# Diagonal loads and zero fills as transfers of 64 partitions, and the fills issued after the first loads of C

**Profiler page.** One profiled execution on the slowest core, in us unless ns is written; L12 is line 12 of the kernel. 1 busy time (PEld: TensorE's weight loads), 2 busy tenths in 40 slices (PEclk: granted clock), 3 DMA queues, 4 the chain that ended last, 5 costly groups with the idle time before them and its releaser, 6 DMA issues.

```text
span 524.4 us, 8923 instructions
## 1 busy us (share of the span) xinstructions
PE 448.6 (86%) x3624; PEld 327.5 (62%) x3624; DVE 372.2 (71%) x399; ACT 294.9 (56%) x410; POOL 323.0 (62%) x155
## 2 busy tenths in 40 slices
PE   8886089859998959989998967989999756999986
PEld 5343076647776737657676845657677655877773
DVE  2665079966879967688579765967757833889891
ACT  3475054594684743876855533695866681556520
POOL 1010099756977827667787735657787634889880
PEclk9999579979999998989999887989999965999999
DMA  7411370000224250001033250001023324000101
GB/s 269 147 52 52 115 280 1 1 0 3 15 86 144 89 185 13 21 1 6 20 114 116 86 184 26 2 20 6 1 83 118 118 93 134 1 21 1 61 0 41
DMA packets 28152, 35.79 MB, mean 68 GB/s; under 512 B 14224, under 2 KB 16912, under 8 KB 28112
## 3 DMA queue, kind: packets, MB, share of 16 engines
q1 hardware_dynamic: 28112, 35.23, 20.6%
HBM read 30.80 MB, written 4.42 MB: 67 GB/s over the span
## 4 chain that ended last, share of the span: by engine, by line
PE 35%; SPq 15%; DMA 10%; DVE 9%; POOL 6%; ACT 6%; issue 4%; POOLq 0%; DVEq 0%; ACTq 0%
SPq L468 13%; PE dbu_ps L644 12%; DMA diag<-diag_dram 10%; PE y_ps L657 10%; POOL prod L504 6%; DVE h L876 5%; PE work_ps L601 3%; PE work_ps L572 3%; DVE u L839 2%; PE work_ps L582 2%; SPq L457 2%; PE work_ps L567 1%; PE dbu_ps L601 1%; ACT u L697 1%; ACT sz L701 1%
## 5 line engine op out<-in xcount | busy, mean ns | idle before, releaser
L504 POOL TENSOR_TENSOR prod<-h,c_rep 128x1024 f32<-128x1024 f32 x127 | 297.8, 2361 | 151.5 <-DMA c_rep<-c_dram 78.3
L876 DVE TENSOR_TENSOR_SCAN h<-d_a,dbu_ps 128x512 f32<-128x512 f32 x256 | 294.2, 1202 | 81.9 <-PE dbu_ps L644 59.8
L782 ACT ACTIVATE d_a<-dt,a_neg 128x512 f32<-128x512 f32 x256 | 179.4, 719 | 140.8 <-DVE h L876 140.3
L644 PE MATMUL dbu_ps<-diag,dtu_rows 64*128 64x128 f32 x2048 | 161.5, 299 | 37.6 <-DMA diag<-diag_dram 26.5
L644 PEld LDWEIGHTS dbu_ps<-diag,dtu_rows 64*128 64x128 f32 x2048 | 136.4, 201 | 89.6 <-issue 34.6
L657 PE MATMUL y_ps<-ident,prod 128*128 128x128 f32 x1024 | 145.9, 289 | 19.1 <-POOL prod L504 19.1
L657 PEld LDWEIGHTS y_ps<-ident,prod 128*128 128x128 f32 x1024 | 117.6, 146 | 46.0 <-POOL prod L504 21.7
L892 DVE TENSOR_TENSOR sz<-y_ps,sz 128x512 f32<-128x512 f32 x16 | 11.1, 691 | 29.2 <-PE y_ps L657 16.2
L567 PE MATMUL work_ps<-w_z,xn 128*128 128x512 f32 x60 | 30.3, 605 | 0.0
L839 DVE SCALAR_TENSOR_TENSOR u<-work_ps,vec,u 128x511 f32<-128x511 f32 (+2 forms) x36 | 26.5, 736 | 3.1 <-ACT u L732 2.7
L563 PE MATMUL work_ps<-xn,w_x 128*128 128x512 f32 x48 | 27.2, 650 | 0.0
(11 more groups left out here) (91 smaller groups left out, 273.9 us busy)
## 6 DMA issues: line engine op xcount, KB each, us to landing
c_rep<-c_dram SPq DMA_DIRECT2D x32, 512.0 KB, 16.4
diag<-diag_dram SPq DMA_DIRECT2D x24, 256.0 KB
x_sb<-in_x_rows SPq DMA_DIRECT2D x4, 512.0 KB, 4.3
xt_sb<-in_x_cols SPq DMA_DIRECT2D x4, 512.0 KB, 3.3
diag_dram<-diag SPq DMA_DIRECT2D x8, 256.0 KB
out_cols<-xt_sb SPq DMA_DIRECT2D x8, 256.0 KB, 2.1
diag<-in_ada_w SPq DMA_DIRECT2D x3, 512.0 KB, 6.2
w_x<-in_in_x_w SPq DMA_DIRECT2D x1, 512.0 KB, 6.7
```

The lines of the kernel that those rows point to most:

```text
L504: nc.gpsimd.tensor_tensor(prod[:, g % RP].rearrange("p n t -> p (n t)"), h[:, g % RH].rearrange("p n t -> p (n t)"), c_rep[:, j, :], ALU.m ...
L644: op = nc.tensor.matmul(bank[:, k * P:(k + 1) * P], lhsT=rows[lane, k, :], rhs=diag[lane, (b * SETS + j) % RS, k].rearrange("p t n -> p (t ...
L782: nc.scalar.activation(d_a[:, i % RA, :], dt[:, q % RT, :], ACT.Exp, scale=a_neg[:, a_col:a_col + 1]).then_inc(da_ready, 1)
L876: nc.vector.tensor_tensor_scan(h[:, g % RH, n, :], d_a[:, i % RA, :], dbu, 0.0, ALU.mult, ALU.add).then_inc(scan_done, 1)
```

**Timings so far.**

- measured time, median: 522.26 us
- profiled execution, its own time: 526.29 us
- its span: 524.4 us
- mean granted clock of TensorE: 0.928
- TensorE busy: 448.6 us (86%)
- VectorE busy: 372.2 us (71%)
- GpSimd busy: 323.0 us (62%)
- ScalarE busy: 294.9 us (56%)

**Reference program.**

```python
ada = silu(c) @ ada_w.T + ada_b;  shift, scale, gate = split(ada, 3)
xn = layernorm(x) * (1 + scale) + shift
x_in, z = split(xn @ in_proj_w.T)
u = silu(causal_depthwise_conv(x_in, 4 taps) + conv_b)
dt_r, B, C = split(u @ x_proj_w.T)
dt = softplus(dt_r @ dt_proj_w.T + dt_proj_b);  A = -exp(A_log)
for t in range(512):
    h = h * exp(dt[t] * A) + (dt[t] * u[t]) outer B[t]
    y[t] = sum_n(h * C[t])
out = x + gate * (((y + u * D) * silu(z)) @ out_proj_w.T)
```

**Modification.** Each fill of `diag_dram` and each load of `diag` was one transfer of 128 partitions whose DRAM side had the dimensions lane (2), row (64) and time (512). It becomes two transfers, one for each lane, whose DRAM side has the dimensions row (64) and time. The counts that are waited for double. The fills no longer stand ahead of SyncE's list: they stand in it at position 4, after the eight loads of C of batch 0 (position -1).

```diff
+        put(4, "sp", "zero")
         for b in range(BATCHES):
             for j in range(J):
                 put(-1 if b == 0 else (b * C - 1) * PASS + 2 * j + 5, "sp", "load_c", j, b)
...
-        def stored_diag(s):
-            return bass.AP(diag_dram.tensor, s * T, [[LANE_AT, LANES], [ROW, LR], [1, T]])
+        def stored_diag(s, r):
+            return bass.AP(diag_dram.tensor, r * LANE_AT + s * T, [[ROW, LR], [1, T]])
...
-            sp.wait_ge(diag_zero, 1)
-            for s in range(SETS):
-                sp.dma_start(stored_diag(s), diag[:, SETS].rearrange("p k t n -> p (k t n)")).then_inc(diag_zeroed, 16)
...
-                    sp.wait_ge(diag_zeroed, 16 * SETS)
+                    sp.wait_ge(diag_zeroed, 16 * LANES * SETS)
...
-                            sp.wait_ge(diag_loaded[i], 16 * loads_of(i, b))
+                            sp.wait_ge(diag_loaded[i], 16 * LANES * loads_of(i, b))
...
+                elif what[0] == "zero":
+                    sp.wait_ge(diag_zero, 1)
+                    for s in range(SETS):
+                        for r in range(LANES):
+                            zeros = diag[r * LR:(r + 1) * LR, SETS].rearrange("p k t n -> p (k t n)")
+                            sp.dma_start(stored_diag(s, r), zeros).then_inc(diag_zeroed, 16)
...
-                    sp.dma_start(diag[:, no % RS].rearrange("p k t n -> p (k t n)"), stored_diag(s)).then_inc(diag_loaded[no % RS], 16)
+                    for r in range(LANES):
+                        rows = diag[r * LR:(r + 1) * LR, no % RS].rearrange("p k t n -> p (k t n)")
+                        sp.dma_start(rows, stored_diag(s, r)).then_inc(diag_loaded[no % RS], 16)
...
-                        pe.wait_ge(diag_loaded[(b * SETS + j) % RS], 16 * loads_of((b * SETS + j) % RS, b) + 16)
+                        pe.wait_ge(diag_loaded[(b * SETS + j) % RS], 16 * LANES * (loads_of((b * SETS + j) % RS, b) + 1))
```

**After the run.** Change in run time: -9.0%.

The changed kernel takes 475.97 us (median of 4 runs, 473.48 to 479.0); the kernel before took 523.1 us (521.23 to 524.1, 4 runs) beside it. The ratio is 0.9105, 95% interval 0.9043 to 0.9168: faster by about 47 us. The profiled execution after has a span of 474.0 us, 50.4 less than before, and a mean granted clock of 0.971 against 0.928.

The account below looks back on a forecast made before the run. The prediction took the start (fills holding SyncE) and the batch boundaries (slow diagonal loads ahead of C) to bound the kernel: 522 - 20 - 22 = 480 us, range 467 to 497 at 8 in 10.

Parts of the forecast that it names:

- The start: Start: fills hold SyncE 31.52 us, delaying C; moving them behind the loads of C wins nearly all of 20.2 us idle.
- C would be there before the product could use it: Start: stores of C go out near 31, first load lands near 38, before the first product could run.
- The cause of the slow transfers: Fills and diagonal loads: outermost dimension 2 seems to use 2 of 16 engines, 52 GB/s, 5.0 us per 256 KB.
- The boundaries: Batch boundaries: faster issue saves about 0.65 us on 19 groups, 12 us at the second, 9 third, 3 first: 24.
- Taking some back for new waits: Batch boundaries: some of the 24 us comes back as other waits, leaving 20 to 22.
- More issues: Strongest way to no gain: 48 loads and 16 fills cost SyncE issues, boundaries grow 8 us each, 526 us; slower 0.02.

**Why the prediction was right.**

The forecast was 480 us; the measured time is 475.97 us, against 523.1 before. The main cause of the gain is that a transfer whose DRAM side has 2 as its outermost dimension runs on 2 of the 16 DMA engines (a DMA share, the mean busy share of the 16 engines, of 0.14 at 52 GB/s while fills ran alone). With one unsplit transfer of 128 partitions and a single row dimension of 128 the kernel took 476.26 us, the time of the whole change; with 4 blocks outermost the share was 0.26 at 102 GB/s. The Trainium skill, page "DMA: Bandwidth & Descriptors", section "Why a DMA increments its semaphore by 16 and not by 1", says that a DMA of SyncE uses the largest number of engines up to 16 that divides the slowest dimension of both sides. By that rule an outermost dimension of 2, 4 or 64 gets 2, 4 and 16 engines, and the traces agree: 0.14, 0.26, and 1.03 with the split fills and loads of C together.

- **The start, forecast at 20 us: right.** The fills held SyncE until 45.4 us. Behind them the two stores of C took 7.65 us to issue and 8.0 more to land, so the first load of C went out at 61.14. VectorE stood idle for 20.2 us, because only three buffers of h exist and the first product lacked C. With the fills alone moved behind the loads of C the kernel took 502.7 us, 21 us less, and C of batch 1 was stored 20.0 us earlier. The forecast that C would be there before the product could use it held too: the product at 42.08 waits for the scan.

- **The cause of the slow transfers: right.** The profile's slices with 0.1 of the DMA engines busy at 52 GB/s carried it, and 256 KB at that rate is the 5 us that a fill took.

- **The boundaries, forecast at 20 to 22 us: right in kind, but sized by a wrong picture.** With the loads alone split the kernel took 494.14 us, 28.5 us less than the 522.62 of the kernel before beside it, and the stores of C, which mark the same point of each batch in both traces, give 31.1 us. The forecast took 3, 12 and 9 us for the three boundaries; they gave 5.6, 9.7 and 15.8. It spread the loss over 19 groups at the second boundary, at 3.9 to 4.0 us a group against 3.2 to 3.3 in stretches that it called undisturbed, and gave no working for the third. The windows that it read 3.2 and 3.3 from lie from 130 to 205 us, which is the first boundary, where loads run too. And the traces show no such spread. Before, ten groups up to the first ones of the new batch took 35.0 us at the second boundary and 35.5 at the third, and the same groups take 35.5 and 36.0 us in the changed kernel: 3.5 to 3.6 us a group is that stage's own pace. The loss falls on the first groups of the new batch. At the third boundary ten groups there took 43.5 us, and 27.5 after. Four products in a row waited for C; before (start us, us, and at the end the wait):

```profile
420.23 2.36 POOL L504 TENSOR_TENSOR prod<-h,c_rep 128x1024 f32<-128x1024 f32 x1 [4.70 <-DMA c_rep<-c_dram]
428.27 2.36 POOL L504 TENSOR_TENSOR prod<-h,c_rep 128x1024 f32<-128x1024 f32 x1 [5.68 <-DMA c_rep<-c_dram]
435.28 2.35 POOL L504 TENSOR_TENSOR prod<-h,c_rep 128x1024 f32<-128x1024 f32 x1 [4.65 <-DMA c_rep<-c_dram]
442.47 14.02 POOL L504 TENSOR_TENSOR prod<-h,c_rep 128x1024 f32<-128x1024 f32 x6 [4.85 <-DMA c_rep<-c_dram]
```

- **TensorE's clock was low at the third boundary; the forecast had no term for it.** From the chain that ended last before, and a window over all engines (busy of PE, PEld, DVE, ACT, POOL, then the clock, DMA share and GB/s):

```profile
422.87 18.27 DMA diag<-diag_dram
441.19 2.08 PE dbu_ps L644 x16
...
448.04 1.09 PE dbu_ps L644 x16
```

```profile
415.00:445.00 30.00, 16.78 (x108) 14.38 (x106) 11.64 (x12) 15.06 (x17) 10.12 (x6) 0.63 0.37 121
```

The last load of `diag` took 18.27 us to land, the longest wait for a transfer on that chain. TensorE, short of work, was granted a clock of 0.63 from 415 to 445 us (busy 16.8 of 30 us), and the first sixteen matmuls behind that load took 2.08 us instead of 1.09. In the changed kernel the stretch from 365 to 395 us shows a clock of 1.00 and TensorE busy for 27.4 us. How much of the 15.8 us is the clock's was not measured apart.

- **Taking some back for new waits: not borne out.** The forecast cut 24 us at the boundaries to 20 to 22 for waits that would replace the old ones. Products do wait longer for the scan in the changed kernel (82.0 us in all instead of 65.1, 7.4 of it at the start), but what is left of the boundaries after all such waits, 28.5 to 31.1 us, is more than the 24; the cut made the miss larger.

- **What the forecast left open: the part of the move.** The start's gain was put down to the fills standing behind the loads of C. Moving them is enough, but it isn't needed: with all transfers split and the fills left in front, the kernel took 475.77 us, because the sixteen half fills are issued in 10.2 us and are out of SyncE's way six microseconds before C can be stored.

- **More issues: no cost that shows.** A pair of loads of `diag` takes SyncE 1.08 us in most rows where one took mostly 0.5 to 1.0, but a load of C behind it takes 0.33 us instead of 4 to 8.

**What to carry to other kernels.**

Look at the DMA share beside the GB/s in a stretch where one kind of transfer runs alone: a share near 2/16 or 4/16 says that the access pattern may have a small outermost dimension. Give both sides a large row dimension outermost, by splitting the transfer or by a layout whose rows merge; 64 and 128 rows did equally well here. A narrow transfer also holds up wide ones that the same engine issues behind it, so price it by everything that stands behind it in the queue. To price a stage, find the first instruction that needs the late data, and compare the groups from there on: before it, the slow loads cost nothing here that shows.

**What the runs showed of the hardware that I had not expected.**

Loads on 2 engines hold up the queue behind them. Before, the issue of a load of C behind a load of `diag` took 4 to 8 us, and it landed 16.4 us later in the median. It does not happen at once: at the third boundary two loads of `diag` were issued in 1.1 us and the third took 3.97 us. The pace fits the two engines' own work. 256 KB at 52 GB/s are 5.0 us, and the eighth part of a 512 KB load of C that would fall to these two is 1.3 us more, so a pair of loads should take 6.3 us, by my estimate from those rates; at the second and third boundaries the pairs were issued 6.5 to 8.1 us apart. With 4 engines the same estimate gives 3.8 us, close to the 3.5 us in which a group passes there, and that was enough to bring the whole gain: the kernel with four blocks outermost took 476.1 us. In it the issue of a load of C took 0.32 to 0.34 us at the first boundary and up to 2.11 us at the second, and it landed 10.3 us later in the median. Whether loads of C on a queue of their own would have gone faster beside the narrow loads was not tried.

Kernels that do the same can differ by a few microseconds where TensorE's clock differs, and this may hide a small gain or loss. In the changed kernel TensorE was busy for 1.74 us of the stretch from 195 to 200 us, and from 200 to 205 us it was granted 0.50 (1.2 GHz). In the kernel with four blocks, whose first product was 2.7 us later, it was busy for 2.19 us of the same stretch and kept 1.00 (2.4 GHz). From the store of C of batch 1 to that of batch 2 the first took 101.8 us and the second 99.0, about as much less as the late start had cost (2.8 us at the store of C of batch 1). Three other traces fit: the kernel with a single row dimension and the one with split fills in front also fell to 0.50 from 200 to 205 us and took 101.7 and 101.8 us, and the one with only the loads split, whose clock was 0.66 from 215 to 220 us, took 99.9. The busy time just ahead doesn't tell the two apart: with the split fills in front TensorE was busy for 2.45 us from 195 to 200 us, and its clock fell all the same. That the clock alone made the difference was not tried.
